# Rows before constants at the start of three stages, early expert weights behind two tiles, zero stores spread over the steps

## The edit

In token choice SyncE's queue loads the identity and the second tile of rows right behind the first; the router's constants go to ScalarE's queue and behind the second tile, the others to GpSimd's queue with a semaphore of their own. ScalarE waits for the second tile before it issues the early expert weights. VectorE normalizes the first tile before it scales the router's weights. In the expert stage the constants that are used late move from SyncE's queue, where they stood behind 8 MB of weights, to ScalarE's. In the attention stage the first rows are loaded ahead of the constants, and the 32 zero stores are issued two at the end of each step instead of all before the first root.

```diff
--- before.py
+++ after.py
@@ -1496,7 +1496,15 @@
             "routed", "logits_out", "found", "exp_done", "spread_ready", "places_done", "shares_ready", "shares_done", "where_ready", "normed_ready", "summed", "merged_out", "kept"))
         rows_in = [sem.from_zero(f"rows_in{i}") for i in both]
         x_in = [sem(f"x_in{i}") for i in range(RING)]
-        CONSTS = 16 * (7 + BATCH + 4 * BATCH)
+        late_in, ident_in = sem.from_zero("late_in"), sem("ident_in")
+        CONSTS = 16 * (2 + 4 * BATCH)
+        LATE = 16 * (4 + BATCH)
+
+        def load_columns(queue, b):
+            for n, m in enumerate((MOD_SB, MOD_CB)):
+                for k in range(HALVES):
+                    column = d["mod"][0, b * GROUPS_PER_BATCH, m * DIM + k * P:m * DIM + (k + 1) * P]
+                    queue.dma_start(mod_T[:, b, n, k:k + 1], column.rearrange("(p a) -> p a", a=1)).then_inc(consts, 16)
 
         sem.start()
         with nc.Block() as block:
@@ -1508,29 +1516,22 @@
                     sync.dma_start(flat(x[g % RING][:, :, :]), chunk_rows(d["x1"], g)).then_inc(x_in[g % RING], 16)
 
                 load_x(0)
-                sync.dma_start(ident[:, :], d["ident"]).then_inc(consts, 16)
-                sync.dma_start(stack[:, :], d["stack"]).then_inc(consts, 16)
-                sync.dma_start(unstack[:, :], d["unstack"]).then_inc(consts, 16)
-                sync.dma_start(ones[:, :], d["ones_square"][0:EXPERTS, :]).then_inc(consts, 16)
-                sync.dma_start(own_pick[:, :], d["own_pick"]).then_inc(consts, 16)
-                sync.dma_start(gate_w[:, :, :], d["gate0_wT"].rearrange("(k p) n -> p k n", p=P)).then_inc(consts, 16)
-                sync.dma_start(gate_b[:, :], d["gate0_b"]).then_inc(consts, 16)
-                for b in range(BATCH):
-                    for n, m in enumerate((MOD_SB, MOD_CB)):
-                        for k in range(HALVES):
-                            column = d["mod"][0, b * GROUPS_PER_BATCH, m * DIM + k * P:m * DIM + (k + 1) * P]
-                            sync.dma_start(mod_T[:, b, n, k:k + 1], column.rearrange("(p a) -> p a", a=1)).then_inc(consts, 16)
-                    sync.dma_start(shift[:, b, :], d["mod"][0, b * GROUPS_PER_BATCH, MOD_SB * DIM:(MOD_SB + 1) * DIM].partition_broadcast(EXPERTS)).then_inc(consts, 16)
-                for g in range(1, GROUPS):
+                sync.dma_start(ident[:, :], d["ident"]).then_inc(ident_in, 16)
+                load_x(1)
+                load_columns(sync, 0)
+                for g in range(2, GROUPS):
                     load_x(g)
 
             @block.tensor
             def _(pe):
-                pe.wait_ge(consts, at(CONSTS))
-                for b in range(BATCH):
-                    for k in range(HALVES):
-                        mm = pe.matmul(mg_ps[0:EXPERTS, 0, 0, b:b + 1], gate_w[:, k, :], mod_T[:, b, 0, k:k + 1], start=(k == 0), stop=(k == HALVES - 1), skip_group_check=True)
-                mm.then_inc(shifted, 1)
+                pe.wait_ge(ident_in, at(16))
+
+                def shift_logits():
+                    pe.wait_ge(consts, at(CONSTS))
+                    for b in range(BATCH):
+                        for k in range(HALVES):
+                            mm = pe.matmul(mg_ps[0:EXPERTS, 0, 0, b:b + 1], gate_w[:, k, :], mod_T[:, b, 0, k:k + 1], start=(k == 0), stop=(k == HALVES - 1), skip_group_check=True)
+                    mm.then_inc(shifted, 1)
 
                 def turn(q, half):
                     n = q * 2 + half
@@ -1552,12 +1553,14 @@
                         mm = pe.matmul(lg_ps[q % 2][:, :], scaled_w[:, b, k, :], hT[q % 2][:, k, :], start=(k == 0), stop=(k == HALVES - 1))
                     mm.then_inc(routed, 1)
 
+                shift_logits()
                 for q in range(ALL_QUADS + 1):
                     if q < ALL_QUADS:
                         turn(q, 0)
                         turn(q, 1)
                     if q > 0:
                         route(q - 1)
+                pe.wait_ge(late_in, LATE)
 
                 def spread_places(b):
                     pe.wait_ge(spread_ready, at(b + 1))
@@ -1587,6 +1590,12 @@
 
             @block.gpsimd
             def _(pool):
+                pool.dma_start(stack[:, :], d["stack"]).then_inc(late_in, 16)
+                pool.dma_start(unstack[:, :], d["unstack"]).then_inc(late_in, 16)
+                pool.dma_start(ones[:, :], d["ones_square"][0:EXPERTS, :]).then_inc(late_in, 16)
+                pool.dma_start(own_pick[:, :], d["own_pick"]).then_inc(late_in, 16)
+                for b in range(BATCH):
+                    pool.dma_start(shift[:, b, :], d["mod"][0, b * GROUPS_PER_BATCH, MOD_SB * DIM:(MOD_SB + 1) * DIM].partition_broadcast(EXPERTS)).then_inc(late_in, 16)
                 for b in range(BATCH):
                     pool.wait_ge(where_ready, at((b + 1) * 2))
                     for n in range(2):
@@ -1597,11 +1606,14 @@
 
             @block.scalar
             def _(act):
+                act.dma_start(gate_w[:, :, :], d["gate0_wT"].rearrange("(k p) n -> p k n", p=P)).then_inc(consts, 16)
+                act.dma_start(gate_b[:, :], d["gate0_b"]).then_inc(consts, 16)
+                load_columns(act, 1)
+                act.wait_ge(x_in[1], at(16))
                 for j in range(SET):
                     act.dma_start(w1[0][j][:, :, :], d["w1_all"][j, 0:DIM, :].rearrange("(k p) n -> p k n", p=P)).then_inc(w1_in[0], 16)
                 for j in range(SET):
                     act.dma_start(w2[0][j][:, :, :], d["w2_all"][j, 0:HIDDEN, :].rearrange("(p c) n -> p c n", p=P)).then_inc(w2_in[0], 16)
-                act.wait_ge(consts, at(CONSTS))
 
                 def root(g):
                     act.wait_ge(var_ready, at(g + 1))
@@ -1647,15 +1659,17 @@
 
             @block.vector
             def _(vec):
-                vec.wait_ge(consts, at(CONSTS))
                 seq = Chain(vec, order)
-                for b in range(BATCH):
-                    for k in range(HALVES):
-                        seq.done(vec.tensor_scalar(scaled_w[:, b, k, :], gate_w[:, k, :], mod_T[:, b, 1, k:k + 1], None, ALU.mult))
-                vec.wait_ge(shifted, at(1))
-                seq.done(vec.tensor_scalar(bias[:, :], mg_ps[0:EXPERTS, 0, 0, 0:BATCH], gate_b[:, :], None, ALU.add))
-                seq.wait()
-                vec.sem_inc(weights_ready, 1)
+
+                def scale_weights():
+                    vec.wait_ge(consts, at(CONSTS))
+                    for b in range(BATCH):
+                        for k in range(HALVES):
+                            seq.done(vec.tensor_scalar(scaled_w[:, b, k, :], gate_w[:, k, :], mod_T[:, b, 1, k:k + 1], None, ALU.mult))
+                    vec.wait_ge(shifted, at(1))
+                    seq.done(vec.tensor_scalar(bias[:, :], mg_ps[0:EXPERTS, 0, 0, 0:BATCH], gate_b[:, :], None, ALU.add))
+                    seq.wait()
+                    vec.sem_inc(weights_ready, 1)
 
                 def normalize(g):
                     rows_of = x[g % RING]
@@ -1728,8 +1742,11 @@
                     for k in range(HALVES):
                         vec.scalar_tensor_tensor(merged[:, k, :, b], mg_ps[:, 0, k, :], mod_T[:, b, 1, k:k + 1], outer[:, k, :], ALU.mult, ALU.add).then_inc(merged_out, 1)
 
-                for g in range(GROUPS):
+                normalize(0)
+                scale_weights()
+                for g in range(1, GROUPS):
                     normalize(g)
+                vec.wait_ge(late_in, LATE)
                 choose(0)
                 find_rows(0)
                 share(0)
@@ -1787,8 +1804,10 @@
         added_up, gated, rows_ready_to_go = map(sem, ("added_up", "gated", "rows_ready_to_go"))
         hit_made, hit_used, once = map(sem, ("hit_made", "hit_used", "once"))
         rows_out = sem.from_zero("rows_out")
-
-        CONSTS = 16 * (4 + BATCH)
+        late_in = sem("late_in")
+
+        CONSTS = 16 * 2
+        LATE = 16 * (2 + BATCH)
 
         def quad(j):
 
@@ -1808,12 +1827,8 @@
 
                 sync.dma_start(members[:, :], d["members"]).then_inc(consts, 16)
                 sync.dma_start(w1_bias[:, :, :], d["w1_bias"]).then_inc(consts, 16)
-                sync.dma_start(w2_bias[:, :], d["w2_all"][:, HIDDEN, :]).then_inc(consts, 16)
                 load_w1(1)
                 load_w2(1)
-                sync.dma_start(earlier[:, :, :], d["earlier"]).then_inc(consts, 16)
-                for b in range(BATCH):
-                    sync.dma_start(gb[:, b, :], mod_row(d, 0, b * GROUPS_PER_BATCH, MOD_GB)).then_inc(consts, 16)
                 for r in range(ROUNDS - 2):
 
                     sync.wait_ge(up_done, at(r + 1))
@@ -1878,6 +1893,10 @@
 
             @block.scalar
             def _(act):
+                act.dma_start(w2_bias[:, :], d["w2_all"][:, HIDDEN, :]).then_inc(late_in, 16)
+                act.dma_start(earlier[:, :, :], d["earlier"]).then_inc(late_in, 16)
+                for b in range(BATCH):
```

(18 more changed lines are left out.)

## The program it belongs to

```python
# layer 0, second half: token choice (32 experts pick 8 tokens each), then the experts
h = _layernorm(x) * (1 + cb) + sb
logits = einsum('bsd,ed->bse', h, gate_w) + gate_b
probs = softmax(logits, axis=-2)                      # over the tokens
vals, idx = top_k(probs.transpose(0, 2, 1), 8)        # per expert
merged = einsum('bked,bke->bed', tok, vals)           # tok: the picked tokens
o = gelu(merged @ w1 + b1) @ w2 + b2                  # per expert, w1 256x1024, w2 1024x256
x = x + gb * scatter_add(o * vals)
# layer 1, first half: attention over a window of 64 tokens
h = _layernorm(x) * (1 + ca) + sa
x = x + ga * window_attention(h)
# layer 1, second half: top 2 of 12 experts, whose outputs go through the buffer "picked"
```

## The kernel as it stood

| what | value |
|---|---|
| median of 3 runs | 3362.7 us (3361.78 to 3369.03) |
| the profiled execution's span | 3363.1 us |
| busy: TensorE / VectorE / ScalarE / GpSimd | 73% / 60% / 40% / 29% |
| mean DMA rate over the span | 148 GB/s |
| token choice, first to last issue of the eight early weight loads | 2.31 us for the first four, then 7.17 us for the other four |
| granted TensorE clock, 1536 to 1579 us / 1676 to 1711 us / 1865 to 1915 us | 0.58 / 0.52 / 0.50 of full speed |

### One profiled run, no edit

How to read it: one execution, slowest core, us unless ns; L and a number is a source line. 1 busy time by engine, 2 the same in 40 slices (tenths; PEclk the granted TensorE clock), 3 DMA queues, 4 the chain that set the end, 5 groups by cost and what they waited for, 6 DMA issues and landing times. The chain is left out here.

```text
span 3363.1 us, 107724 instructions
## 1 busy us (share of the span) xinstructions
PE 2446.5 (73%) x42096; PEld 1818.5 (54%) x42096; DVE 2012.8 (60%) x5544; ACT 1330.3 (40%) x3183; POOL 974.7 (29%) x1241
## 2 busy tenths in 40 slices
PE   5988896348888874663666188788887259999990
PEld 2555555335555554552233165556655159999980
DVE  2377888935666653544711267777777575555547
ACT  3666675235666653441500044444443002222223
POOL 0222232114555550110000122222221016666650
PEclk8999997555555556876767599999998589999995
DMA  2457797764444436665198712222211602222218
GB/s 99 150 190 271 246 332 247 282 252 106 103 100 105 96 81 190 189 192 215 35 363 344 293 37 66 66 66 66 66 60 42 216 20 85 88 88 81 54 35 303
DMA packets 350838, 497.37 MB, mean 148 GB/s; under 512 B 120140, under 2 KB 269999, under 8 KB 345960
## 3 DMA queue, kind: packets, MB, share of 16 engines
q1 hardware_dynamic: 261896, 275.28, 25.4%
q0 software_dynamic: 67392, 176.90, 16.3%
q10 hardware_dynamic: 21408, 43.52, 3.4%
HBM read 311.69 MB, written 190.46 MB: 149 GB/s over the span
## 5 line engine op out<-in xcount | busy, mean ns | idle before, releaser
L1106 ACT ACTIVATE ss_write_ps<-ss_state,ss_gammas 128x64 f32<-128x64 f32 x1024 | 263.2, 302 | 195.9 <-DVE ss_state L1154 195.9
L2840 PE MATMUL se_up_ps<-se_xT,se_w 128*128 128x128 f32 x2176 | 266.6, 276 | 0.0
L477 PE MATMUL dc_rows_ps<-dc_weights,dc_hT 128*128 128x512 f32 x512 | 258.6, 629 | 7.8 <-ACT dc_rows L606 6.4
L2848 PE MATMUL se_y_ps<-se_w,se_aT 128*128 128x256 f32 x1088 | 257.2, 379 | 0.0
L2840 PEld LDWEIGHTS se_up_ps<-se_xT,se_w 128*128 128x128 f32 x2176 | 255.2, 193 | 0.2 <-DVE se_w L2905 0.2
L2905 DVE COPY se_w<-mx_weights 128x2048 f32 x136 | 167.9, 1236 | 144.2 <-issue 132.7
L2803 POOL DMA_INDIRECT scratch_picked<-se_y,se_give x136 | 198.4, 1459 | 68.5 <-issue 52.7
L2797 POOL DMA_INDIRECT se_xs<-scratch_h,se_take x136 | 141.7, 1042 | 258.0 <-DVE se_take L2922 244.3
L1154 DVE TENSOR_TENSOR ss_state<-ss_write_ps,ss_block_mask 128x128 f32<-128x128 f32 x512 | 129.9, 292 | 134.3 <-PE ss_write_ps L1071 134.3
L1071 PE MATMUL ss_write_ps<-ss_solved,ss_k_rows 16*64 16x64 f32 x4096 | 180.8, 322 | 37.6 <-DVE ss_solved L1149 36.7
L2848 PEld LDWEIGHTS se_y_ps<-se_w,se_aT 128*128 128x128 f32 x1088 | 196.4, 190 | 21.1
(11 more groups left out here) (388 smaller groups left out, 5538.6 us busy)
## 6 DMA issues: line engine op xcount, KB each, us to landing
scratch_rows<-dc_rows POOLq DMA_DIRECT2D x64, 512.0 KB, 6.0
scratch_vw<-dc_out POOLq DMA_DIRECT2D x64, 512.0 KB, 5.9
ex_w<-in_w_all SPq DMA_DIRECT2D x32, 1024.0 KB
dc_c_rows<-scratch_rows SPq DMA_DIRECT2D x64, 384.0 KB, 5.5
w_first<-in_w_all SPq DMA_DIRECT2D x24, 1024.0 KB, 18.8
ss_wq_rows<-scratch_vw SPq DMA_DIRECT2D x128, 128.0 KB, 2.3
scratch_picked<-wa_zeros ACTq DMA_DIRECT2D x32, 512.0 KB, 14.3
cb_y<-scratch_picked SPq DMA_DIRECT2D x32, 512.0 KB, 9.1
```

The costliest lines, as they stand in the source:

```text
L477: mm = pe.matmul(to, hT[i][:, k, :], weights[:, k, columns], start=(k == 0), stop=(k == HALVES - 1), skip_group_check=True)
L1106: ins = act.activation(write_ps[b][:, k, 0:WIDTH], state[b][:, k, :], ACT.Copy, scale=gammas[i][:, b, k, c:c + 1])
L2840: mm = pe.matmul(up_ps[i % 2][:, c * P:(c + 1) * P], w[i % (2 * AHEAD)][:, k * DFF + c * P:k * DFF + (c + 1) * P], xT[i % 2][:, k, :], sta ...
L2848: mm = pe.matmul(y_ps[i % 2][:, 0:DIM], aT[i % 2][:, c, :], w[i % (2 * AHEAD)][:, HALVES * DFF + c * DIM:HALVES * DFF + (c + 1) * DIM], st ...
```

## Timing with the edit

Change in run time: -1.5%.

The changed kernel takes 3314.06 us (median of 4 runs, 3312.24 to 3315.36); the kernel before took 3365.86 us in the runs beside it. The ratio is 0.9845, with a 95% interval of [0.9831, 0.9858]: 51.8 us less.

A forecast was written before the change was run, and what follows sets the result against it. The prediction saw compute engines standing still at three stage starts while DMA queues work, with the expert stage bound by loads. Gains of 14 + 10 + 29 less 4 make 49 us: likeliest 3314 us, 8 times in 10 between 3301 and 3329.

The forecast's parts named there:

- Token choice: Start of token choice: x tiles first bring ScalarE's first square root near 1571 instead of 1586; gain 14 us.
- Attention's start: Before attention's first root: 32 zero stores' issue leaves, ending VectorE's 31.03 us standstill except a 1.3 us table load; gain 29 us.
- The spread stores in the steps: Attention's 16 steps: two zero stores return in each, charged 4 us of ScalarE's issue time.
- Experts: Expert stage, bound by loads: projection starts 21 us earlier, gaining only 6.5 us of empty queue plus restarts and gaps; 10 us.
- The danger that the forecast named: Attention's steps: each spread store holds ScalarE about 1.06 us, 34 us on the path; other gains fail; 3368 us; slower 0.02.

## Looking back

### Why the forecast of the time held, and which of its terms did not

The main cause of the measured 51.8 us is that ScalarE no longer issues the 32 zero stores in one lump. The lump stood ahead of the attention stage's first root (ScalarE's square root of the variance) and kept VectorE idle for 31.03 us; with the stores spread over the steps the wait is 1.64 us, and the stage's first scores come 30.0 us sooner. With the zero stores alone put back before the root, the kernel took 3340.5 us instead of 3314.1, 26.4 us more. Token choice gave 16.1 us, the experts 8.2 and the rest of attention 0.2; the parts that the change doesn't touch took 2.4 us more ahead of token choice and 0.5 us less behind attention in the two profiled executions. Together these are the 52.6 us between the two spans.

The forecast was 3314 us, 49 us less than before: 14 for token choice, 10 for the experts, 29 for attention's start, less 4 for the stores in the steps. That the median came to 3314.06 is partly luck. The three stages gained 54.5 us, 5.5 more than forecast, with misses of +2.1, -1.8, +1.0 and +4.2 us in the four terms; the unchanged parts took 1.9 back, and the kernel before itself was at 3362.7 us in the runs that the forecast started from and at 3365.9 with one run more.

- **Attention's start, forecast 29 us, measured 30.0.** The mechanism was as forecast: the stores leave the path, a table load of 1.28 us stays on it. The Trainium skill, page "ScalarE: Activation LUTs", section "What ACT_TABLE_LOAD costs", gives about 1283 ns for the load, which the trace's 1.28 us bears out. The drain of about 1380 ns that it adds does not show here: ScalarE had stood idle for 47 us, started the load 0.1 us after VectorE's last step, and VectorE waited 1.64 us in all. The other part of the change in this stage, rows ahead of constants, carries nothing that shows: with the rows alone put back behind the constants the first scores came 51.7 us after the stage's first issue of a transfer instead of 51.0, while kernels that leave this stage alone have 50.6 to 51.6. The moments wait for the modulation rows behind both.
- **The spread stores in the steps, charged with 4 us, cost nothing.** This term failed: from the first scores to the stage's end the kernel takes 688.15 us with 32 stores in the steps and 688.35 without; the changed kernel with the lump put back takes 688.36. Two stores occupy ScalarE's queue for 0.81 us at the end of a step, and ScalarE then waits for TensorE's next transposes anyway. The second step of the kernel after:

```profile
1963.46 0.82 ACTq L2349 DMA_DIRECT2D scratch_picked<-wa_zeros  x2
1976.92 0.59 ACT L2296 COPY wa_hT<-wa_tr_ps 128x512 f32<-128x512 f32 x1 [13.10 <-PE wa_tr_ps L2170]
```

  ScalarE's waits in that stretch (us in total, times, longest), kernel before:

```profile
ACT wa_hT L2273 <- PE wa_tr_ps L2147: 220.6, 30, 15.1
```

and after:

```profile
ACT wa_hT L2296 <- PE wa_tr_ps L2170: 218.9, 30, 15.2
```

  Of thirty such waits the longest are 15 us. Their sum, which counts the engine idle while its queue issues, is all but the same (1.7 us less): the issue sits in time that was idle.
- **Experts, forecast 10 us, measured 8.2.** The mechanism held, the size was off. The queue stood nearly empty for 8 us (9 GB/s), of which the forecast took 6.5 from the projection's length and added 3.5 for restarts and gaps of the first rounds; the rate of the later rounds is 403 GB/s in both kernels with the DMA engines busy, so there was little more to win. With the late constants alone put back behind the weights the first projection (the first product of tokens and weights) started 21.6 us later and the stage ended 7.8 us later.
- **Token choice, forecast 14 us, measured 16.1.** The first root was forecast to come after the second tile (about 12 us after the stage's first issue) and 9.5 us of issuing weight loads. These make 21.8 us, but the forecast put the root at 23.3: by its own terms the sum has 1.5 us too many. The second tile came later, at 14.7 us, and the issue took 6.8 us; the two errors nearly cancel, and the root came at 21.5 us, 17.0 sooner than before. Less the 1 us of scaling behind the first tile, that is the 16.1 us. One reason was wrong as well: it is not the wait for the second tile that sets the root. Without that wait the issue began 11 us earlier, took 17.9 us and ended at the same 21.4 us, and the stage kept its 114.9 us; why it ended at the same moment stays open. The 39.95 us that the forecast names as VectorE's wait for constants include 9.1 us ahead of the stage; the sum does not use them.
- **Where token choice's gain comes from.** Two parts overlap. With the old order on VectorE but the new queues the stage took 116.7 us; with the new order but the old queues 122.7; with both 114.9, with neither 131.1. The queues bring the constants in 16 us after the first issue instead of 31 and keep the second tile ahead of them; the order makes VectorE's first tile independent of them. The early weights, which the change puts behind two tiles, do not hold VectorE up: issued beside the tiles they delayed the first by 0.1 us, and VectorE began the second 28.2 us after the first issue in both kernels.

The Trainium skill, page "DMA: Bandwidth & Descriptors", section "Issuing engines are not separate DMA queues", says that transfers started by several engines run on the same 16 DMA engines, and that spreading them saves only the time to initiate them, "which is usually small relative to the DMA itself". The trace agrees for one store of the lump, whose issue took 1066 ns (median) against 14.3 us from issue to landing; but 32 of them in a row made 33.83 us of ScalarE. In token choice more than issue time was saved: with all constants on one queue, the eight columns and two rows of the modulation were issued until 15.4 us after the stage's first issue and were in at 31 us; with the columns on two queues and the rows on a third, the columns were issued within 4 us and were in at 16.2 us, and at 16.3 us with the early weights issued beside the tiles. What of this comes from the earlier issue and what from the place in the queue was not separated.

The danger that the forecast named, that each spread store holds ScalarE as long as in the lump, did not come true: a store's issue took 330 ns in the steps, against 1066 ns in the lump.

### What to carry to other kernels

What stands behind an issue in an engine's program waits for it: the first root of attention came after 33.83 us of issuing, though its input was ready 29.5 us earlier. A few issues at a time, where the engine waits for another one anyway, cost nothing here (688.15 against 688.35 us). In a stage that is bound by its loads, moving the first compute earlier is worth only the time in which the queue stood empty (8 us in the experts, whose stage gained 8.2), not the time by which the compute moved (21.5 us). When one change moves queues and an engine's order together, undo each alone: in token choice either gives half or more of the gain (14.4 and 8.4 of 16.1 us), and one of the moves (weights behind the tiles) gives none.

### What was not expected of the hardware

- The time to issue the same DMA differs several times over: a 512 KB zero store took 330 ns (median) with two at a time and 1066 ns in a lump of 32. The issue of the eight 1 MB weight loads took 9.5 us in the kernel before, 6.8 behind the second tile and 17.9 beside the first two tiles. What held the longer ones was not tested.
- An issue did not stop what stood ahead of it: in the first step of the changed kernel a table load ran on ScalarE from 1917.87 to 1919.15, while ScalarE's queue issued two stores from 1918.25 to 1919.06.
- 8 MB of weights on another queue hardly delayed the first 2 MB tile, even issued at the same moment: VectorE could begin it 9.0 us after its issue then (old queues, new order on VectorE), 8.9 us with the weights 3.5 us behind it, and 8.8 us with the weights held back until the second tile was in.
